# LayerNorm's eps in VectorE's aggregate, column totals ahead of weight decoding, and a held weight load

**Trace summary.** The page is one execution under the profiler, slowest core; times in us unless marked ns, Lnnn a source line. Parts: engine busy times, 40 slices in busy tenths (PEclk is TensorE's granted clock), DMA queues, the critical chain, the costliest instruction groups (busy, mean ns, idle before and its releaser), DMA issues.

```text
span 270.2 us, 4049 instructions; the slowest of 8 cores (267.9 to 270.2 us)
## 1 busy us (share of the span) xinstructions
PE 252.6 (93%) x1441; PEld 213.3 (79%) x1441; DVE 180.9 (67%) x404; ACT 122.2 (45%) x214; POOL 98.1 (36%) x136
## 2 busy tenths in 40 slices
PE   6899897999999999999979999999999797999990
PEld 4788457888888888888868888898788365989990
DVE  3699886988989864427884533379744976563645
ACT  1497833465455434332512427453335521463412
POOL 2158457776776850006570005404200345100002
PEclk9799999999999999999999999999999999999997
DMA  6944300232230013000000085000000000000002
GB/s 144 246 128 120 116 0 2 61 115 90 89 94 23 2 44 150 2 0 0 2 0 0 1 236 209 1 2 0 0 2 0 0 0 1 4 0 2 0 0 78
DMA packets 8323, 13.29 MB, mean 49 GB/s; under 512 B 1360, under 2 KB 7392, under 8 KB 8048
## 3 DMA queue, kind: packets, MB, share of 16 engines
q1 hardware_dynamic: 8304, 13.05, 16.2%
HBM read 12.52 MB, written 0.52 MB: 48 GB/s over the span
## 4 chain that ended last, share of the span: by engine, by line
PE 76%; DVE 10%; issue 4%; ACT 4%; POOL 2%; DMA 2%; DVEq 0%; SPq 0%; POOLq 0%; ACTq 0%
PE ps L335 23%; PE ps L337 22%; PE ps L336 22%; PE ps L351 3%; PE ps L345 2%; DMA x<-x_in 2%; DVE xn L900 2%; DVE xl L908 1%; PE ps L596 1%; ACT qT L738 1%; PE ps L490 1%; DVE ps L985 1%; POOL frstd L1323 1%; ACT xh L670 1%; DVE hsum L1167 1%
## 5 line engine op out<-in xcount | busy, mean ns | idle before, releaser
L335 PE MATMUL ps<-xl,wfh 128*128 128x512 f32 (+1 forms) x136 | 52.6, 387 | 2.9 <-DVE hid L1058 1.5
L337 PE MATMUL ps<-xh,wfl 128*128 128x512 f32 (+1 forms) x136 | 52.0, 382 | 0.0
L336 PE MATMUL ps<-xh,wfh 128*128 128x512 f32 (+1 forms) x136 | 51.8, 381 | 0.0
L757 ACT ACTIVATE hh<-hid 128x512 fp32r<-128x512 f32 x32 | 20.2, 632 | 49.3 <-DVE hid L1058 49.3
L1064 DVE TENSOR_TENSOR hl<-hid,hh 128x512 fp32r<-128x512 f32 x32 | 29.8, 930 | 15.4 <-ACT hh L757 15.4
L335 PE MATMUL ps<-wfl,hh 128*128 128x256 f32 x128 | 36.2, 283 | 0.0
L336 PE MATMUL ps<-wfh,hh 128*128 128x256 f32 x128 | 36.2, 283 | 0.0
L337 PE MATMUL ps<-wfh,hl 128*128 128x256 f32 x128 | 36.2, 283 | 0.0
L1378 POOL TENSOR_TENSOR weight<-code,sc 128x384 f32<-128x384 fp8e4 x32 | 32.1, 1024 | 8.9 <-DVE code L960 8.9
L1058 DVE TENSOR_TENSOR hid<-hid,ps 128x512 f32<-128x512 f32 x32 | 21.7, 678 | 19.9 <-PE ps L337 12.6
L335 PEld LDWEIGHTS ps<-xl,wfh 128*128 128x128 f32 x136 | 25.7, 189 | 7.5 <-DVE hid L1058 1.7
(11 more groups left out here) (190 smaller groups left out, 552.0 us busy)
## 6 DMA issues: line engine op xcount, KB each, us to landing
pk<-packed SPq DMA_DIRECT2D x16, 192.0 KB, 2.5
sc<-scales SPq DMA_DIRECT2D x16, 192.0 KB
w1raw<-w SPq DMA_DIRECT2D x1, 1408.0 KB, 8.4
w2raw<-w SPq DMA_DIRECT2D x1, 1408.0 KB, 12.4
x<-x_in SPq DMA_DIRECT2D x4, 256.0 KB, 5.9
wcraw<-wl SPq DMA_DIRECT2D x1, 1024.0 KB, 6.4
waraw<-wqkv SPq DMA_DIRECT2D x3, 256.0 KB, 6.2
out<-x SPq DMA_DIRECT2D x2, 256.0 KB, 2.2
```

The costliest lines, as they stand in the source:

```text
L335: pe.matmul(dst, ah, bl, start=start and k == 0, stop=False, skip_group_check=not group_check)
L336: pe.matmul(dst, ah, bh, start=False, stop=False, skip_group_check=not group_check)
L337: last = pe.matmul(dst, al, bh, start=False, stop=stop and k == n - 1, skip_group_check=not group_check)
L757: act.activation(hh[n % SLOTS][:], hid[par][:], ACT.Copy).then_inc(S["hid_hi"], 1)
```

**Timings so far.**

| | before |
|---|---|
| time, median of 3 runs | 271.02 us (270.91 to 271.99) |
| profiled execution: its time / span of its slowest core (core 1) | 271.97 us / 270.2 us |
| spans of the 8 cores | 267.9 to 270.2 us |
| granted TensorE clock, mean: core 1 / core 4 (the shortest span) | 0.988 / 0.998 |
| TensorE busy | 252.6 us (93%) |
| VectorE / ScalarE / GpSimd busy | 180.9 / 122.2 / 98.1 us |
| chain that ended last | TensorE 76%, VectorE 10%, issue 4%, ScalarE 4%, GpSimd 2%, DMA 2% |

**Reference program.**

```python
def _layernorm(x, axis=-1, eps=1e-05):
    m = jnp.mean(x, axis=axis, keepdims=True)
    v = jnp.var(x, axis=axis, keepdims=True)
    return (x - m) / jnp.sqrt(v + eps)

def _L0_attn_ref(x, W, b):
    q, k, v = jnp.split(x @ W + b, 3, axis=-1)
    qn = q / jnp.linalg.norm(q, axis=1, keepdims=True)   # over the 1024 tokens
    kn = k / jnp.linalg.norm(k, axis=1, keepdims=True)
    kv = jnp.sum(kn * v, axis=1, keepdims=True)
    return qn * kv                                        # (4, 1024, 256)

x = x + _layernorm(_L0_attn_ref(_layernorm(x), W, b))
x = x + _layernorm(_L0_ffn_ref(_layernorm(x), ...))   # 4-bit weights x scales, 256 -> 2048, gelu(gate)*up, -> 256
x = x + _layernorm(_L1_attn_ref(_layernorm(x), ...))  # linear attention, 16 heads
x = x + _layernorm(_L1_ffn_ref(_layernorm(x), ...))   # 8 experts, top 2
```

**Modification.** The eps of every LayerNorm is no longer added by a GpSimd instruction: the statistics of a row get a third group of three numbers, written once at the start (0, 0, eps x 256), which VectorE's aggregate takes in. Behind the QKV projections, ScalarE evaluates the last keys and queries ahead of packing step 4 and of the high part of step 2, and VectorE makes the codes of step 4 after the first scaling of q and the low part of step 2 after the normalised piece FB + 1. The scaling of the first piece releases its transposes chunk by chunk, 3 dummy products there become 1, and 6 at the start become 7. At the start the load of the q weights is issued only when piece 0 of x has landed, and piece 2 of x is loaded ahead of the v weights.

```diff
-        fstats, top = place("fstats", [P, 2, PT, 6], F32, top)
+        fstats, top = place("fstats", [P, 2, PT, 9], F32, top)
...
+        mstats, top = place("mstats", [P, 2, PT, 9], F32, top)
...
+        def update_stats_of(U):
+            return (mstats if UB <= U < UC else ustats)[:, U % 2]
...
             load_projection(K)
+            sp.wait_ge(x_loaded[0], 16)
             load_projection(Q)
             sp.dma_start(bq[:], bqkv).then_inc(S["consts"], 16)
+            load_piece(2)
             load_projection(V)
-            load_piece(2)
             load_piece(3)
...
             def attention_turn(U):
-                if U == 0:
-                    pe.wait_ge(S["scaled"], 1)
-                else:
+                if U > 0:
                     pe.wait_ge(S["scaled_act"], U)
-                for t in range(PT):
-                    for k in range(KC):
+                for k in range(KC):
+                    if U == 0:
+                        pe.wait_ge(S["scaled"], k + 1)
+                    for t in range(PT):
                         at = U * PW + t * P
...
             pe.wait_ge(S["idle_ready"], 1)
-            keep_clock(6, width=PW)
+            keep_clock(7, width=PW)
...
             pe.wait_ge(S["k_done"], NG * KC)
-            keep_clock(3)
+            keep_clock(1)
...
             keys(1, 0)
             queries(1, 0)
+            keys(1, 1)
+            queries(1, 1)
             pack(EARLY)
             dequant_hi(2)
-            keys(1, 1)
-            queries(1, 1)
...
-                    last = dve.bn_stats(fstats[:, s, t, :], x[:, p * PT + t, :])
+                    last = dve.bn_stats(fstats[:, s, t, 0:6], x[:, p * PT + t, :])
...
+                else:
+                    dve.wait_ge(S["eps_ready"], 6)
...
             codes(3)
-            codes(EARLY)
-            dequant_lo(2)
...
             scale(0)
+            codes(EARLY)
             update_stats(UA, "u_turned", 1)
...
             front_norm(FB + 1)
+            dequant_lo(2)
             front_lo(FB + 1)
...
-                pool.tensor_scalar(fvar[:, s], fmv[:, s, :, 1], EPS, None, ALU.add).then_inc(S["f_var"], 1)
-                pool.wait_ge(S["f_var"], F + 1)
-                pool.tensor_tensor(frstd[:, s], fvar[:, s], neghalf[:, 0:PT], ALU.pow).then_inc(S["f_rstd"], 1)
+                pool.tensor_tensor(frstd[:, s], fmv[:, s, :, 1], neghalf[:, 0:PT], ALU.pow).then_inc(S["f_rstd"], 1)
...
-                pool.tensor_scalar(uvar[:, s], umv[:, s, :, 1], eps, None, ALU.add).then_inc(S["u_var"], 1)
-                pool.wait_ge(S["u_var"], U + 1)
-                pool.tensor_tensor(urstd[:, s], uvar[:, s], neghalf[:, 0:PT], ALU.pow).then_inc(S["u_rstd"], 1)
+                pool.tensor_tensor(urstd[:, s], umv[:, s, :, 1], neghalf[:, 0:PT], ALU.pow).then_inc(S["u_rstd"], 1)
...
+            for t, eps in ((fstats, EPS), (ustats, EPS), (mstats, EPS / FP8_UNIT ** 4)):
+                pool.memset(t[:, :, :, 6:8], 0.0).then_inc(S["eps_ready"], 1)
+                pool.memset(t[:, :, :, 8:9], eps * D).then_inc(S["eps_ready"], 1)
...
             front(FB + 1)
-            pool.wait_ge(S["f_xn"], FB + 2)
+            pool.wait_ge(S["dq_lo_v"], 2)
             dequant_lo(EARLY - 1)
```

More of the change, by code:

```diff
@@ L83, in build_program @@
         mask, top = place("mask", [P, P], F32, top)
-        fstats, top = place("fstats", [P, 2, PT, 6], F32, top)
+        fstats, top = place("fstats", [P, 2, PT, 9], F32, top)
         fmv, top = place("fmv", [P, 2, PT, 2], F32, top)
-        fvar, top = place("fvar", [P, 2, PT], F32, top)
         frstd, top = place("frstd", [P, 2, PT], F32, top)
-        ustats, top = place("ustats", [P, 2, PT, 6], F32, top)
+        ustats, top = place("ustats", [P, 2, PT, 9], F32, top)
+        mstats, top = place("mstats", [P, 2, PT, 9], F32, top)
         umv, top = place("umv", [P, 2, PT, 2], F32, top)
-        uvar, top = place("uvar", [P, 2, PT], F32, top)
         urstd, top = place("urstd", [P, 2, PT], F32, top)
@@ L237, in build_program @@
                  "idle_ready half_ready wa_hi wa_lo "
-                 "f_stats f_mv f_var f_rstd f_xn f_turned f_hi f_lo "
-                 "u_turned u_stats u_mv u_var u_rstd u_shift u_off u_added x_shifted end_mean end_centred end_added "
+                 "eps_ready f_stats f_mv f_rstd f_xn f_turned f_hi f_lo "
+                 "u_turned u_stats u_mv u_rstd u_shift u_off u_added x_shifted end_mean end_centred end_added "
                  "proj k_copied k_done v_done q_done dq_pack dq_f dq_code dq_w dq_hi dq_lo dq_lo_v col_tot col_rn col_rnkq col_c scaled scaled_act "
@@ L916, in update_stats @@
                 for t in range(PT):
-                    last = dve.bn_stats(ustats[:, s, t, :], update_source(U)[:, t, :])
+                    last = dve.bn_stats(update_stats_of(U)[:, t, 0:6], update_source(U)[:, t, :])
                 last.then_inc(S["u_stats"], 1)
@@ L922, in update_stats @@
                 for t in range(PT):
-                    last = dve.bn_aggr(umv[:, s, t, :], ustats[:, s, t, :])
+                    last = dve.bn_aggr(umv[:, s, t, :], update_stats_of(U)[:, t, :])
                 last.then_inc(S["u_mv"], 1)
@@ L991, in scale @@
                     cols = slice(p * PW, (p + 1) * PW)
-                    last = dve.tensor_scalar(qT[:, m, cols], qT[:, m, cols], colc[:, m:m + 1], None, ALU.mult)
-                last.then_inc(S["scaled"], 1)
+                    dve.tensor_scalar(qT[:, m, cols], qT[:, m, cols], colc[:, m:m + 1], None, ALU.mult) \
+                        .then_inc(S["scaled"], 1)
             dve.memset(hid0[:, 0:PW], 1.0).then_inc(S["idle_ready"], 1)
@@ L1280, in end_stats @@
                 dve.wait_ge(S["e_down"], MC + p)
-                ins = dve.bn_stats(ustats[:, p, t, :], update_source(UD + p)[:, t, :])
+                ins = dve.bn_stats(ustats[:, p, t, 0:6], update_source(UD + p)[:, t, :])
                 if t == PT - 1:
@@ L1328, in update_rstd @@
                 s = U % 2
-                eps = EPS / FP8_UNIT ** 4 if UB <= U < UC else EPS
                 pool.wait_ge(S["u_mv"], U + 1)
```

**After the run.** The kernel now needs 1.2% less time.

The changed kernel takes 268.03 us (267.72 to 268.82, 4 runs) beside 271.5 us for the kernel before (270.91 to 272.18, 4 runs): ratio 0.988, interval 0.9856 to 0.9904, so 3.3 us faster. The profiled execution took 267.93 us; its slowest core, core 3, has a span of 266.1 us (the other cores 264.6 to 265.8). TensorE is busy 249.4 us (94%) instead of 252.6, GpSimd 91.7 instead of 98.1 with 116 instructions instead of 136, VectorE 179.5 instead of 180.9, ScalarE 122.1 instead of 122.2.

The account below looks back on a forecast made before the run. The prediction took TensorE as the bound, with only its pauses open to shortening. Terms of 2.0 (start), 1.5 (totals) and 0.5 us (eps) summed to 4.0 us off 271.0, giving 267.0 us, range 264.9 to 269.3.

Parts of the forecast that it names:

- the eps: Front of the experts: no eps instruction on GpSimd gives 0.5 us; the others, 0.3 us each, are mostly covered.
- the totals: Behind the QKV projections: with decoding moved away, colc comes near 31.2 us instead of 32.7, giving 1.5 us.
- the start: Before the first transposes: 0.5 us from piece 1 landing earlier, 1.5 from the clock holding; 2.0 us on the slowest core.
- the moved decoding: Behind the QKV projections: the moved codes and low part fall into pauses of VectorE; no size of its own.
- the held load: At the start: holding back the q weights lets piece 1 of x land some 0.5 us earlier than 5.9 us.
- most are covered ... in the MLP by products: In the MLP: the eps instructions' 0.3 us each is hidden behind TensorE's products, so their removal gains nothing there.
- the opening premise: Projections and long products: TensorE works without pause; only pauses at the start, behind projections and between blocks can be shortened.
- The way to the other side: Start and MLP: q weights 1.5 us late, clock falls anyway, MLP products wait 1.9 us; near 272.4 us; slower: 0.04.

**Why the prediction of 267.0 us held, and which of its terms did not.**

The time of 268.03 us lies in the predicted range of 264.9 to 269.3 us. The main cause of the measured 3.3 us is in two parts of the change, each timed by itself: the eps in VectorE's aggregate, 1.9 us (ratio 0.9928, 0.9906 to 0.995), and the totals ahead of the decoding, 1.5 us (0.9942, 0.9919 to 0.9964). The third, the start, is worth nothing (1.0002, 0.9985 to 1.0019). The three ratios multiplied give 0.987, the change measured 0.988. The prediction had the sum, 4.0 us, from a wrong split: 2.0 for the start, 1.5 for the totals, 0.5 for the eps. Two errors of opposite sign met, so that the time came out this near is in part luck.

- **The totals, 1.5 us predicted, 1.5 measured: right, and for the reason given.** VectorE and ScalarE did decoding between the last sums and the totals, while TensorE had no more products. From the end of the products to colc, the scale of the columns, it was 2.89 us on the slowest core, and is 1.55 us now; from the end of the products to the first transpose the median core went from 4.01 to 2.05 us. Moving only ScalarE's two evaluations gained nothing (ratio 1.0009, 0.9987 to 1.0031), since VectorE then waited 1.35 us for a packing that came later. What was said of the moved decoding, that it falls into pauses, is true only of the whole change: with this part alone 1.8 us were gained behind the products and 0.5 us came back in the MLP, where VectorE waited 0.33 us for GpSimd's rstd.

- **The start, 2.0 us predicted, nothing measured (ratio 1.0002): wrong. The step that failed was to take one core of one execution for the kernel.** The prediction read the start on core 1, the slowest of the profiled execution (270.2 us, mean granted clock 0.988): a pause of 2.10 us, the clock at 0.50 behind it, dummies of 1.91 us. The other seven cores of that same trace had dummies of 1.03 us there. With 7 dummies none of 24 cores (the change, the start alone, the change without the hold) had dummies of 1.9 us, with 6 dummies 2 of 32 did, with 4 dummies 6 of 8. A low clock at the start does cost: with 4 dummies the kernel took 1.0 us more (ratio 1.0036, 1.0022 to 1.0051), though five of those six cores had not yet come up to the high clock, and only one fell back from it as core 1 had. But with 6 dummies such cores are few, and the seventh, which came together with the held load, saved nothing that the median shows. The table of cores, and the dummies' durations on each of them, stood in the trace of before and would have shown it.

- **The held load, 0.5 us of those 2.0: wrong too.** Piece 1 was late (5.88 us) on the core that was read, but taken up at 4.3 to 4.5 us on cores 0, 2, 4 and 7, where there was nothing to win. With the start's part alone the median core ended its projections 0.7 us earlier than before (27.6 us in place of 28.3), but the slowest did not (28.7 us, as the slowest before that kept its clock, 28.6), and 0.5 us of the median core's gain was lost again behind the first store of the output (4.12 us to the end in place of 3.60; why is open). With the hold and the order undone and all else changed the kernel took 267.55 us, not more than the 268.03 us with them; that it is less is not shown, since the intervals of the two ratios overlap.

- **The eps, 0.5 us predicted, 1.9 measured: the mechanism was right, its size was not.** The front of the experts gave the 0.52 us that was read there (the wait behind the dummies fell from 0.77 to 0.25 us). The step that failed was "most are covered ... in the MLP by products", and with it the opening premise that TensorE works without a pause through the long products. It ran dry for 1.50 us at 139 us, and what held it goes back to GpSimd. There a low-part product of 4.6 us on GpSimd holds a VectorE instruction of 0.69 us for 4.98 us, and GpSimd starts it when its last rstd is done. One addition less on GpSimd brings all of this forward: 0.33 us at this place, and 0.1 us in the MLP's first tiles. Further 0.24 us came behind the first attention, where the dummies were taken to end last and in fact the normalised piece did (4.53 us from the first dummy to the transposes, 4.29 without the addition), 0.18 us in the second attention's projections and 0.09 us in the routing. These places make 1.5 us; the rest of the 1.9 is not placed, and it lies within the interval (1.4 to 2.5 us). Read stage by stage, the whole change gains 3.2 us and the two parts alone 1.35 and 1.65 us, so the 0.5 us that is no longer paid back is for the most part offset by what both parts gain at the same places, and 0.2 us is left; the ratios are too wide to show that.

- **The way to the other side, 272.4 us, did not come.** Its pieces were seen small: loads that come late (0.76 us on one core), decoding paid back (0.5 us, only with the totals part alone). In the profiled execution of the changed kernel no core had dummies of 1.9 us; in another execution one core had a mean granted clock of 0.988 and a span of 267.0 us, so that it can still happen is not ruled out.

**What to carry to other kernels.**

Read a term of the sum on all cores before pricing it: what only the slowest core of one profiled execution shows is not in the median. A tiny instruction on an engine that is 36% busy can be worth its time at every place where it stands between two other engines; look for the waits of the bounding engine, also deep inside the stage that seems full, and follow each back by two steps. And where totals wait on several engines, moving the work of one of them can gain nothing until the others' lists are cleared too.

**What the runs showed of the hardware.**

- VectorE was held by GpSimd for a whole instruction: `hl<-hid,hh` took 4.98 us instead of 0.69 while GpSimd's 4.62 us product ran, and ended 0.55 us behind it; in the kernel with the eps part alone 4.65 us, again 0.55 us behind. The Trainium skill, page "SBUF — State Buffer", section "SBUF: two separate sides", states that the two share a port pair which whoever starts first locks for its whole instruction, and that a VectorE operation with two SBUF inputs needs it too, against a GpSimd operation that reads SBUF. Here all inputs of both lie in SBUF and GpSimd started first (at 130.71 us, VectorE at 130.90), and the trace agrees.
- The granted clock of a window did not always tell the level: with 4 dummies at the start, core 0 showed 1.00 in the window where its dummies took 1.92 us, and core 1 showed 0.50 for the same 1.91 us; at the 2.4 GHz level they take 1.03. Core 0's first record of a change, to full, stands at 12.8 us, and ahead of it the window shows 1.00 for want of a record. The duration of a known product is the surer sign. The Trainium skill, page "TensorE: Matmul & The Clock Gate", section "Seeing it yourself", warns that the clock events of such traces have been unreliable; this trace agrees in so far as no event tells the level ahead of the first one.
- VectorE's aggregate takes a third group of three numbers at almost no cost: two of 9 numbers took 0.26 to 0.27 us, two of 6 took 0.25, while the addition that it replaces took 0.22 us and 0.3 us until the next instruction on GpSimd started.
